# The match of keys in a sort, made by ScalarE in two passes in place of VectorE's one comparison

**Profiler page.** One profiled execution on the slowest core, in us unless ns is written; L12 is line 12 of the kernel. 1 busy time (PEld: TensorE's weight loads), 2 busy tenths in 40 slices (PEclk: granted clock), 3 DMA queues, 4 the chain that ended last, 5 costly groups with the idle time before them and its releaser, 6 DMA issues. The chain is left out here.

```text
span 7539.7 us, 121420 instructions
## 1 busy us (share of the span) xinstructions
PE 5264.5 (70%) x33223; PEld 3817.7 (51%) x33224; DVE 4594.3 (61%) x11222; ACT 1419.1 (19%) x3237; POOL 4339.4 (58%) x5208
## 2 busy tenths in 40 slices
PE   1787888785255555655655545999999999899940
PEld 1786666664144444444444444555555555477730
DVE  3967777653755555555555455565555555677777
ACT  0002333332000000000000001222222222166630
POOL 0003888787377777777777712666555565456640
PEclk9999888765577777777777666999999999899965
DMA  1001222111533333333333686111111112711128
GB/s 45 0 0 50 64 60 64 60 59 50 173 104 104 104 104 104 104 104 104 104 104 104 91 152 135 38 37 37 37 37 31 37 37 37 31 41 41 41 95 328
DMA packets 356018, 574.78 MB, mean 76 GB/s; under 512 B 100018, under 2 KB 259248, under 8 KB 347162
## 3 DMA queue, kind: packets, MB, share of 16 engines
q0 software_dynamic: 153984, 270.69, 17.6%
q1 hardware_dynamic: 123828, 236.42, 9.5%
q10 hardware_dynamic: 77922, 64.19, 2.6%
HBM read 458.15 MB, written 112.87 MB: 76 GB/s over the span
## 5 line engine op out<-in xcount | busy, mean ns | idle before, releaser
L983 POOL DMA_INDIRECT ns_got<-xs_d,ns_index x1880 | 1803.2, 959 | 693.5 <-issue 551.5
L1006 PE MATMUL ns_part<-ns_got,ns_spread 128*128 128x256 f32 x3760 | 1370.3, 543 | 1167.7 <-DMA ns_got<-xs_d,ns_index 1012.6
L1006 PEld LDWEIGHTS ns_part<-ns_got,ns_spread 128*128 128x128 f32 x3760 | 1045.6, 285 | 1492.3 <-issue 1229.2
L1288 POOL DMA_INDIRECT am_got<-tab_d,am_index x1192 | 1138.3, 955 | 1013.4 <-ACT am_index L1303 680.3
L1028 DVE TENSOR_TENSOR agg<-agg,ns_part 128x256 f32 x1880 | 792.0, 421 | 1110.0 <-PE ns_part L1006 996.8
L1413 DVE TENSOR_REDUCE am_most<-am_spread 128x4 f32<-128x512 f32 x1192 | 805.1, 690 | 785.5 <-PE am_spread L1349 666.9
L1789 PE MATMUL ex_h_ps<-ex_ut,ex_w 128*128 128x256 f32 x2368 | 732.1, 436 | 0.0
L722 POOL DMA_INDIRECT rec_gnn<-g_grains,g_index x468 | 579.5, 1238 | 214.8 <-issue 142.0
L1809 PE MATMUL ex_y_ps<-ex_w,ex_hid 128*128 128x256 f32 x2368 | 675.7, 408 | 0.6 <-ACT ex_hid L1800 0.6
L1349 PE MATMUL am_spread<-am_side_t,am_head 36*128 36x512 bf16 x1192 | 478.6, 402 | 82.5 <-DVE am_most L1413 82.2
L1789 PEld LDWEIGHTS ex_h_ps<-ex_ut,ex_w 128*128 128x128 f32 x2368 | 437.1, 205 | 186.2 <-issue 144.9
(11 more groups left out here) (333 smaller groups left out, 8026.9 us busy)
## 6 DMA issues: line engine op xcount, KB each, us to landing
co_y<-y_d SPq DMA_DIRECT2D x14, 3584.0 KB, 13.9
g_keys<-bucket_gnn SPq DMA_DIRECT2D x52, 792.0 KB
y_d<-ex_y SPq DMA_DIRECT2D x49, 768.0 KB, 4.2
ns_got<-xs_d,ns_index POOLq DMA_INDIRECT x1880, 2.8
g_keys<-bucket_gat SPq DMA_DIRECT2D x32, 792.0 KB
am_got<-tab_d,am_index POOLq DMA_INDIRECT x1192
xs_d<-sl_out ACTq DMA_DIRECT2D x14, 896.0 KB, 6.1
x_d<-rt_x ACTq DMA_DIRECT2D x14, 896.0 KB, 6.3
```

The costliest lines, as they stand in the source:

```text
L983: pool.indirect_dma_start(got[:, slot, g], None, xs_d, bass.IndirectOffsetOnAxis(ap=index[:, slot, g:g + 1], axis=0)).then_inc(gathered[sl ...
L1006: pe.matmul(part[:, g, 0:D], spread[:, slot % 2, g], got[:, slot, g], start=True, stop=True).then_inc(multiplied, 1)
L1288: pool.indirect_dma_start(got[:, slot, g, 0:TABW], None, tab_d, bass.IndirectOffsetOnAxis(ap=index[:, slot, g:g + 1], axis=0)).then_inc(ga ...
```

**Old kernel.**

- median of 3 runs: 7563.01 us (7561.09 to 7571.57)
- profiled execution, its own time: 7541.48 us
- its span: 7539.7 us
- TensorE matmul busy: 5264.5 us (70%)
- VectorE busy: 4594.3 us (61%)
- ScalarE busy: 1419.1 us (19%)
- GpSimd busy: 4339.4 us (58%)
- from 650 to 1350 us (gnn blocks): TensorE, VectorE, ScalarE, GpSimd busy: 601.35, 533.41, 248.24, 537.96 us; granted clock 0.84
- from 1380 to 1810 us (gat blocks), the same: 345.81, 249.94, 154.78, 345.70 us; granted clock 0.66

**Reference program.**

```python
deg = maximum(segment_sum(ones, dst, 12500), 1)          # 212500 edges (src, dst), 12500 nodes, 256 features
r = deg ** -0.5
x = x + r * segment_sum(r[src] * layernorm(x)[src] * edge_weight, dst, 12500)
u = layernorm(x)
# a graph attention layer over 131072 edges + loops, 4 heads x 4 experts, gives scores
# top 2 of 4 experts, softmax gate
x = x + sum_e gate[e] * (gelu(u @ W1[e] + b1[e]) @ W2[e] + b2[e])
```

**Modification.** The comparison leaves VectorE. ScalarE makes the match of block `step + 1` in the middle of its eight groups of block `step`: first the square of key minus the partition's number into `apart`, then the positive part of one minus that into `match`. For whole numbers this is 1 where they are equal and 0 elsewhere. Block 0's match is made ahead of the loop, and ScalarE's loop of the last list ends a round sooner so that no match is made past the last block.

```diff
--- before.py
+++ after.py
@@ -662,6 +662,9 @@
         digit = sb("digit", [P, P, 2], BF16)
         keys = sb("keys", [P, 2, BLOCK_EDGES], BF16)
         match = sb("match", [P, 2, BLOCK_EDGES], BF16)
+        apart = sb("apart", [P, BLOCK_EDGES], BF16)
+        own_tile = sb("own_tile", [P, 2], F32)
+        squared, tiled_off = sem("squared"), sem("tiled_off")
         ahead = sb("ahead", [P, 4, FOUR, P], BF16)
         reach = sb("reach", [P, 2, LOCAL], BF16)
         place_i = sb("place_i", [P, BLOCK], I32)
@@ -730,10 +733,24 @@
 
         @block.scalar
         def _(act):
+            def compare(step, slot, i):
+                act.wait_ge(keys_in[slot % 2], 16 * (step // 2 + 1) if isinstance(step, int)
+                            else 32 * i + 16 * (slot // 2 + 1))
+                act.activation(apart[0:B], keys[0:B, slot % 2], ACT.Square, bias=own_tile[0:B, 0:1]).then_inc(squared, 1)
+                act.wait_ge(squared, step + 1)
+                wait(act, ranked, GROUPS * (step - 1))
+                act.activation(match[0:B, slot % 2], apart[0:B], ACT.Relu, bias=own_tile[0:B, 1:2], scale=-1.0
+                               ).then_inc(matched, 1)
+
+            act.wait_ge(tiled_off, 2)
+            compare(0, 0, 0)
+
             def body(step, slot, i, at):
                 s, due = at.s, at.due
                 if due(step):
                     for g in range(GROUPS):
+                        if g == GROUPS // 2 and (not isinstance(step, int) or step + 1 < blocks):
+                            compare(step + 1, slot + 1, i)
                         act.wait_ge(paired, GROUPS * step + g + 1)
                         wait(act, ranked, GROUPS * step + g - 3)
                         act.activation(ahead[:, g % 4].rearrange("p c e -> p (c e)"), pair_ps[:, g % 4],
@@ -744,7 +761,8 @@
                     wait(act, scattered[k % 2], 16 * GRAIN_COLS * (m // 2 if isinstance(m, int) else 2 * i + (slot // 2 - 1)))
                     act.activation(grains[s.name][:, k % 2, :, 1], grid_ps[:, k % 2, 2 * GRID:3 * GRID], ACT.Copy).then_inc(laned, 1)
             for at in starts:
-                run_steps(act, at.s.blocks, lambda *a: body(*a, at), lag=2, first=at.first_block)
+                run_steps(act, at.s.blocks, lambda *a: body(*a, at), lag=2, first=at.first_block,
+                          rounds=at.s.blocks // 4 - (1 if at is starts[-1] else 0))
 
         @block.tensor
         def _(pe):
@@ -818,6 +836,8 @@
             tt, ts, red, copy = dve.tensor_tensor, dve.tensor_scalar, dve.tensor_reduce, dve.tensor_copy
             iota_f, iota_b, pidx = C["iota_f"], C["iota_b"], C["pidx"]
 
+            ts(own_tile[:, 0:1], pidx[:], -1.0, None, ALU.mult).then_inc(tiled_off, 1)
+            dve.memset(own_tile[:, 1:2], 1.0).then_inc(tiled_off, 1)
             chain.put(copy(digit[:], iota_b[:, :].unsqueeze(2).to_broadcast([P, P, 2])))
             chain.put(dve.memset(one_of_two[:, 0:1], 0.0))
             chain.put(dve.memset(one_of_two[:, 1:2], 1.0))
@@ -900,10 +920,7 @@
             def body(step, slot, i, at):
                 s, due, W, Q = at.s, at.due, at.s.words, at.s.planes
                 if due(step):
-                    dve.wait_ge(keys_in[slot % 2], 16 * (step // 2 + 1) if isinstance(step, int)
-                                else 32 * i + 16 * (slot // 2 + 1))
                     wait(dve, ranked, GROUPS * (step - 1))
-                    ts(match[0:B, slot % 2], keys[0:B, slot % 2], pidx[0:B, 0:1], None, ALU.is_equal).then_inc(matched, 1)
                     ts(reach[0:B, slot % 2], number[0:B, :], at.total[0:B, bass.ds(step - at.first_block, 1)], None,
                        ALU.is_ge).then_inc(reached, 1)
                 m, k = step - 1, slot - 1
```

**Estimate beforehand.** GpSimd's scatters bound the sort before; the chain of ScalarE and TensorE would after. 52 x (19.6 - 13.9) + 32 x (18.2 - 14.1) = 296 + 131 = 427 us more gave 7990 us, range 7890 to 8090.

**Effect.** The edit cost 4.9% of the run time.

| | before | after |
|---|---|---|
| median | 7563.89 us (4 runs, 7561.09 to 7571.57) | 7934.76 us (4 runs, 7920.24 to 7941.4) |
| ratio | | 1.0486, 95% interval 1.0468 to 1.0504 |
| profiled execution's span | 7539.7 us | 7931.5 us |
| ScalarE busy | 1419.1 us | 1991.6 us |
| VectorE busy | 4594.3 us | 4492.6 us |

The change costs 371 us; 7990 us was forecast, with a range from 7890 to 8090. VectorE was relieved of 102 us of work, and ScalarE took on 572 us more.

What follows compares the result with a forecast made beforehand.

Steps and rivals of the forecast that it cites:

- GpSimd's scatter issues bound the sort before: In the sort's 84 blocks, nine scatter issues and their gaps fill 13.9 us of a gnn, 14.1 of a gat block.
- TensorE has only four buffers ahead: In a sort block, TensorE stops about two groups after ScalarE's fourth and waits for the two passes.
- A pass takes 3.6 us: ScalarE's pass over 4096 elements at 0.83 ns an element; both 7.2 us, range 3.0 to 4.0 us a pass.
- Both passes lengthen the chain of ScalarE and TensorE: In a sort block, 7.2 us of passes can't hide behind the grid matmuls (5.43 us), which come after the groups.
- A gnn block becomes 19.6 us: In the sort's 52 gnn blocks, 19.6 us instead of 13.9, 296 us in all.
- the sum: Gnn block: 0.6 first group + 5.1 groups + 7.2 passes + 0.8 last places + 5.4 grid; all blocks: 427 us more.
- 0.5 us for a lower clock: In a gnn block, 0.5 us added for a lower granted clock while TensorE idles, 19.1 to 19.6 us.
- A gat block becomes 18.2 us: In the sort's 32 gat blocks, 18.2 us instead of 14.1, grid matmuls about 3.5 us, clock lower; 131 us in all.
- Taking the comparison off VectorE: In the sort, removing VectorE's 1.28 us match gains at most some 0.5 us a block, through GpSimd's issues.
- The strongest way to the other side: In the sort, passes run in slack, GpSimd keeps pace: 84 x 0.5 us less, about 7520 us; faster given 0.04.

**Why the prediction was right.**

The main cause of the 371 us is that ScalarE's two passes, 3.70 and 3.71 us for 4096 elements, stand between the fourth and the fifth of the eight groups that TensorE needs from it, in a block whose time was 14 us. TensorE takes its work in order: it stood still for 556.5 us in 84 blocks, 6.6 us each on average, and the grid matmuls, which could have filled the hole, come behind the groups. Before, it had waited for other things, 103.0 us for VectorE's loads and 101.1 us for its match, and these waits are all but gone (5.3 us). With the same two passes after the eighth group the kernel took 7635.61 us, where it takes 7934.76 with them in the middle and 7563.89 without the change.

Point by point:

- *GpSimd's scatter issues bound the sort before, at 13.9 and 14.1 us a block.* Right; away from the ends of its list a gat block took 14.4. After the change GpSimd waits 525.5 us for ScalarE, 76.3 before. With one pass in place of two, and VectorE making the match from it, the kernel took 7610.22 us, and the sort's second part, the 32 gat blocks, took 440.8 us against 455.7 before: there the pass hid under GpSimd altogether.
- *TensorE has only four buffers ahead and stops after about two more groups.* It stopped, but after three, and not for a buffer. TensorE makes a group's place matmuls two groups behind its pair matmuls, so the place matmul of the fifth group held it: in one gnn block it waited 6.52 us there for ScalarE, with the eighth pair group not yet begun. The cost is the same, as ScalarE's fifth group comes behind the two passes either way.
- *A pass takes 3.6 us, by 0.83 ns an element from ScalarE's passes over 1024 and 1792 elements.* Measured 3.70 us. The Trainium skill, page "ScalarE: Activation LUTs", section "Rules for kernel authors", gives about 0.3 us an instruction and 0.83 ns an element, an estimate of 3.70 us for 4096; the trace agrees. The same table says to leave `relu` and the like to VectorE, which is up to about three times as fast per element in bf16. Here VectorE's comparison of the same tile took 1.28 us, so one pass was 2.9 times, and the two 5.8 times as long.
- *Both passes lengthen the chain of ScalarE and TensorE by all of their time.* Right, and shown by dose: with a third pass of 3.70 us in the same place the kernel took 8241.53 us, 307 us more, 3.65 us a block (3.84 by the ratios). The sort loses less than two passes a block, 371 us and not 84 x 7.4 = 622, because the chain was shorter than GpSimd's block before: 19.4 - 7.4 = 12.0 us against 13.9 in a gnn block, 17.1 - 7.4 = 9.7 us against 14.1 in a gat block.
- *A gnn block becomes 19.6 us, 5.7 more.* Measured 276.5 / 52 = 5.3 us more, a mean with the short last blocks in it. In the middle of the list three blocks take 58.08 us (the first of ScalarE's two passes starts at 914.84 us in one and at 972.92 us in the third after it), 19.4 each. The grid matmuls were busy for 276.7 / 52 = 5.3 us a block, about the 5.4 that the sum used. The sum without its 0.5 us for a lower clock was 19.1; the granted clock did fall, from 0.84 (650 to 1350 us before) to 0.71 (700 to 1600 us after).
- *A gat block becomes 18.2 us, 4.1 more.* This is the term that was mis-sized: 94.6 / 32 = 3.0 us more, so 95 us instead of 131, which is 36 of the 56 us that the sum was too high. In the middle of the list a block takes 17.1 us (the first pass starts at 1896.38, 1913.45 and 1930.53 us). The sum had 3.5 us for the grid matmuls, and they took 96.4 / 32 = 3.0 us. Its terms make 17.2 us, so it allowed 1.0 us for a lower clock. The clock was no lower on average: 0.70 (1690 to 2180 us) where it had been 0.67 (1400 to 1820 us) before. The groups around the passes came quickly, three in 1.57 us of ScalarE's time, where before about half of the groups in gat blocks were 1.07 us apart.
- *Taking the comparison off VectorE gains at most 0.5 us a block, by easing GpSimd.* GpSimd's issues did get shorter: their mean fell from 1238 to 1186 ns and from 1266 to 1163 ns, 944.1 to 890.0 us in all, 0.64 us a block. But it had become slack. With the comparison back on VectorE and the two passes kept as dead work the issues took 935.9 us, so the comparison alone is 0.55 us a block, and the kernel took 7925.12 us, the same as the changed kernel within the interval.
- *The strongest way to the other side, passes in slack at 7520 us.* It didn't come about, and moving the passes behind the eighth group, into slack, shows why it wouldn't have been reached: 7635.61 us. The gnn blocks then ended within 4.8 us of where they ended before, but a gat block took 16.4 us on average instead of 14.2. There the granted clock was 0.61, most of TensorE's groups came 1.07 us apart, where they come every 0.65 us in gnn blocks, and eight groups at that pace plus 7.4 us are longer than GpSimd's block. Why the clock was lower there stays open.

The granted clock as a cause by itself wasn't isolated: no run changed it alone. That a third pass cost its own length, within 4%, bounds it.

**What to carry to other kernels.**

Before work is moved to an engine because it looks idle (19% busy here), look at who waits for that engine and when: a long operation put between two short ones that an in-order engine needs costs its whole length, less only the slack that another bound leaves. Put it where the consumer has other work to do, here after the last group, beside the grid matmuls, and check that the round of the helping engine still fits the period at the lower clock. And price what is taken away from the waits behind it: VectorE, the relieved engine, had waited 355.3 us in the sort for GpSimd's scatters before, and waited 834.4 us for TensorE after.

**What the runs showed of the hardware.**

GpSimd's DMA issues are longer where a large elementwise operation of VectorE runs at the same time. From the timelines of VectorE and GpSimd before, while VectorE compared two tiles of 128x4096 (911.55 to 913.83 us, both inputs in SBUF):

```profile
911.55 2.28 DVE L933 TENSOR_TENSOR g_one_lane<-g_digit,g_lane 128x4096 bf16<-128x4096 bf16 x1
...
910.84 0.97 POOL L722 DMA_INDIRECT rec_gnn<-g_grains,g_index  x1 [0.30 <-issue]
912.11 2.56 POOL L722 DMA_INDIRECT rec_gnn<-g_grains,g_index  x1 [0.30 <-issue]
914.98 1.03 POOL L722 DMA_INDIRECT rec_gnn<-g_grains,g_index  x1 [0.30 <-issue]
```

One issue grew from 0.97 to 2.56 us; beside the match's comparison, one took 1.59 us. For the comparison a run shows it as the cause: with it put back on VectorE in the changed kernel the mean issue went from 1186 to 1257 ns in gnn blocks and from 1163 to 1207 ns in gat blocks. The Trainium skill, page "GPSIMD Engine Reference", section "1. Specifications", says that GpSimd's SBUF interfaces are shared with VectorE and contended by its instructions with two SBUF inputs or in a 2-port mode; these rows agree, though no run here separated the port from other causes. ScalarE's passes over 4096 elements did nothing of the kind to GpSimd: in the changed kernel three issues in a row beside them, with VectorE idle (916.91 to 920.42 us), took 0.96 to 0.97 us:

```profile
916.91 0.97 POOL L725 DMA_INDIRECT rec_gnn<-g_grains,g_index  x1 [0.30 <-issue]
918.19 0.97 POOL L725 DMA_INDIRECT rec_gnn<-g_grains,g_index  x1 [0.30 <-issue]
919.46 0.96 POOL L725 DMA_INDIRECT rec_gnn<-g_grains,g_index  x1 [0.30 <-issue]
```

The granted clock didn't follow the work in one direction. In the gnn blocks it fell from 0.84 to 0.71 while TensorE's busy share fell from 86% to 63%. In the gat blocks it rose a little, from 0.67 to 0.70, while the share fell from 78% to 58%. With the passes after the groups it was 0.61 there, at a share of 70%.
